# Expert results of a graph and mixture-of-experts kernel: plain scatters to a slot per token and rank, added in a last pass, in place of accumulating scatters

## The chip, the cores and the metric

One Trainium2 chip (trn2), one core. The metric is the device time of one execution in microseconds (us); lower is better.

## The reference

Two residual layers work on x, 10000 tokens of 128 numbers in float32.

```
x1  = x  + relu(adj @ (item_feat @ W_item.T + b_item) + layernorm(x) @ W_user.T + b_user)
out = x1 + ffn(layernorm(x1))
ffn: logits = xt @ Wr + br, over 8 experts; the 2 largest softmax probabilities, rescaled to sum 1
     y_e = gelu((LN(xt) * ln_g[e] + ln_b[e]) @ W1[e] + b1[e]) @ W2[e] + b2[e], H = 512
     out_token = sum over its 2 experts of weight * y_e
```

The matrix adj is 10000 by 10000 in float32, 400 MB. Each token thus has two expert results (rank 0 and rank 1), each weighted, and both are added to its row of x1.

## The kernel before

**Stage 1, the graph layer.** It runs over CH = 20 chunks of U = 512 tokens (the last has 288 rows, of which SKIP = 16 were already done). Per chunk adj comes in by six pieces (`load_adj`, queues of SP and ACT), VectorE transposes them, TensorE multiplies, and the result becomes `x1`, which SP stores in plain rows to `out` (step of SP, i == 2). For each token and each rank a row of 130 numbers goes to the region of its expert in the scratch tensor `region_dram` ("expert_regions"): the normalised token, the number of its row in `out` (column 128, from `place_f` and `place_last`, written in `dispatch_rows`) and its weight (column 129). GpSimd does this by plain indirect scatters (`dispatch`, L654), 8 for a chunk, 128 rows each.

**Between the stages** SP and ACT fill what is left of the regions' last tiles with padding rows (`fill_up`), whose place is one of 512 spare rows behind `out`, and VectorE makes a table of tiles (`table`): which expert and which rows of the scratch each of NT = 47 tiles of 512 rows has. VectorE and ScalarE prepare the experts' weights.

**Stage 2, the experts.** Every engine runs its own `tile` function over the 47 tiles, in order, and semaphores join them. Per tile k:

- SP (`load_tile`, L495) loads the tile's 512 rows to `xs` (260 KB, names `spare<-expert_regions` in the trace), two buffers.
- TensorE (`tile`, L855 to L886) does the up projection of tile k (12 matmuls, L867), turns tile k+1 (`turn_in`, 4 transposes, L384), does the down projection of tile k-1 (12 matmuls, L879) and turns tile k-2 back to rows (4 transposes, L390), which wait until VectorE has emptied the bank `ps_l` of the tile before.
- ScalarE applies gelu (L583), makes the rounded halves `x_hi` (L572) and `h_hi` (L589) and the result `yT` (L594).
- VectorE (`tile`, L1174) makes `x_lo` (L1162), copies the places and weights out of `xs` (L1165), copies the expert's weights (L1142, L1154), makes `h_lo` (L1180) and last `y_rows` of tile k-2: the result in `ps_l` times `weight_now` (L1188).
- GpSimd (`tile`, L712 to L729) copies the places and weights of the tile to `place_now` and `weight_now` (L720, L721) and sends `y_rows` with four indirect scatters of 128 rows of 512 bytes that add to `out` (L727, `compute_op=ALU.add`).

The order around the change is set by these waits. GpSimd's copies for tile k wait for all four scatters of tile k-2 to have landed, and its scatters of tile k for those of tile k-1, since two additions to one row must not meet:

```
if not k.fixed or k.c >= 1:
    wait_alone(pool, y_added, k.c * 64)
for t in range(4):
    pool.indirect_dma_start(
        out=out, out_offset=...place_now[:, k.s, t:t + 1]..., in_=y_rows[:, k.s, t, :],
        in_offset=None, compute_op=ALU.add).then_inc(y_added, 16)
```

VectorE's L1188 waits for `y_turned`, for `weight_now_ready` (so for GpSimd's L721, which stands behind the scatters of the tile before on GpSimd) and for the scatters that read the same half of `y_rows`. The kernel ends when the last scatter has landed.

Of the kernel before, what the change touches and what calls it, by code (L numbers as in the profile page):

```python
# [42 lines left out]
def graph_moe_kernel(nc, x, adj, item_feat, W_item, b_item, W_user, b_user,  # L43
# [33 lines left out]
    assert tuple(out.shape) == (N + U + SKIP, D)  # L77
    region_dram = nc.dram_tensor("expert_regions", [E * CAP + U, ROW], F32, kind="Internal").ap()

    with ExitStack() as ctx:  # L80
# [83 lines left out]
        weight_now = sb("weight_now", [P, 2, 4])  # L164
# [103 lines left out]
        place_now_ready = sem("place_now_ready")  # L268
        weight_now_ready = sem("weight_now_ready")
        y_added = sem("y_added")  # L270
        rest_zeroed = sem("rest_zeroed")
# [150 lines left out]
        def _(sp):  # L422
# [50 lines left out]
            sp.dma_start(out[N:N + U, :].rearrange("(t p) d -> p t d", p=P), fill[:, :, 0:D]).then_inc(rest_zeroed, 16)  # L473
            sp.dma_start(out[N + U:N + U + SKIP, :], fill[0:SKIP, 0, 0:D]).then_inc(rest_zeroed, 16)
# [416 lines left out]
        def _(dve):  # L891
# [101 lines left out]
            def dispatch_rows(k):  # L993
# [9 lines left out]
                for n in range(K):  # L1003
                    ins = dve.tensor_copy(rows[:, k.s, 0:T, n, D].bitcast(U32),
                                          (place_last if k.last else place_f)[:, 0:T])
                ins.then_inc(xn3_ready, 1)
# [209 lines left out]
```

## Time and profile before

| what | value |
|---|---|
| device time, median of 3 runs | 1955.09 us (1951.07 to 1961.04) |
| span of the profiled execution, first to last instruction | 1949.0 us |
| the runs' median above that span | 6.1 us |
| TensorE, VectorE, GpSimd, ScalarE busy | 89%, 76%, 69%, 31% of the span |
| stage 2 | from 1426 us to the end, some 523 us |

The three times are of runs beside the profiled one; of that one the span is what is known, so the sum below is made within the span and carried over with the 6.1 us. Busy is the time in which an engine executes; the slices of the page show how it is spread, the timeline shows single instructions, and "idle before" names what released the engine after a pause. L numbers are lines of the kernel before.

### The profile page before, as it was taken

To read this page: it belongs to the slowest core of one execution; us is meant where nothing else is said; L and a number is where in the kernel's file an instruction comes from. 1 tells how busy PE (TensorE), PEld (TensorE's weight loads), DVE (VectorE), ACT (ScalarE), POOL (GpSimd) and SP (SyncE) were. 2 spreads that over 40 slices of the span, in tenths; PEclk is the share of its full clock that TensorE was granted. 3 is DMA by queue.
4 is the path that set the end of the run, shared out by engine and by line. 5 is a ranking of instruction groups with operands and counts; after the bars stand their busy time and mean duration, and the time that the engine had idled before them with its cause. 6 is when DMAs were issued, how large, how long until landed. Compare 5 with 4: busy or idle time off the path is not lost.

```text
span 1949.0 us, 23956 instructions
## 1 busy us (share of the span) xinstructions
PE 1726.5 (89%) x6278; PEld 1087.3 (56%) x6278; DVE 1487.4 (76%) x2404; ACT 601.4 (31%) x549; POOL 1336.6 (69%) x1208
## 2 busy tenths in 40 slices
PE   2999999999999999999999999999677777777772
PEld 2655555555555555555555555556565555555551
DVE  0878899999989999999999999998765445444441
ACT  1322222222222212222222222122255555555550
POOL 0476667877786787677777867877726676666776
PEclk9999999999999999999999999999779888998885
DMA  9799999999999999999999999997544343333432
GB/s 224 240 322 321 325 315 309 334 332 300 325 338 322 317 324 332 314 313 331 332 312 315 332 322 321 317 333 218 147 76 52 47 54 51 47 52 48 52 40 26
DMA packets 365554, 459.69 MB, mean 236 GB/s; under 512 B 33736, under 2 KB 361984, under 8 KB 365504
## 3 DMA queue, kind: packets, MB, share of 16 engines
q1 hardware_dynamic: 196848, 231.95, 40.7%
q10 hardware_dynamic: 136528, 204.39, 32.6%
q0 software_dynamic: 32128, 22.76, 8.9%
q8 instruction: 23, 0.38, 0.1%
q14 instruction: 27, 0.22, 0.0%
HBM read 428.48 MB, written 30.52 MB: 236 GB/s over the span
## 4 chain that ended last, share of the span: by engine, by line
PE 39%; DVE 22%; POOL 14%; issue 13%; DMA 8%; ACTq 2%; POOLq 1%; ACT 0%; DVEq 0%; SPq 0%
PE bank L775 23%; DVE adjT L946 12%; POOL out_rows L727 11%; DMA out_rows<-spare,place_now 8%; PE bank L788 4%; PE bank L783 4%; PE bank L785 4%; DVE xn L934 4%; POOL expert_regions L654 1%; DVE rows L999 1%; POOL adj_rest L645 1%; DVE ln_stats L922 1%; ACTq L375 1%; PE bank L762 1%; PE bank L384 1%
## 5 line engine op out<-in xcount | busy, mean ns | idle before, releaser
L946 DVE STREAM_TRANSPOSE adjT<-nat 128x3328 f32<-128x3328 f32 x238 | 834.3, 3543 | 87.7 <-PE bank L788 87.7
L645 POOL TENSOR_TENSOR adj_rest<-adjT,adj_high 128x512 fp32r<-128x512 f32 (+1 forms) x600 | 732.8, 1254 | 214.1 <-ACT adj_high L547 214.1
L775 PE MATMUL bank<-adjT,h_rows 128*128 128x512 f32 (+1 forms) x1920 | 831.1, 586 | 2.5 <-DVE h_rows L917 1.8
L775 PEld LDWEIGHTS bank<-adjT,h_rows 128*128 128x128 f32 x1920 | 359.7, 191 | 414.9 <-issue 403.2
L547 ACT ACTIVATE adj_high<-adjT 128x2560 fp32r<-128x2560 f32 (+1 forms) x120 | 274.9, 2291 | 795.4 <-PE bank L788 795.4
L727 POOL DMA_INDIRECT out_rows<-spare,place_now x188 | 324.0, 1723 | 172.7 <-DMA out_rows<-spare,place_now 93.3
L783 PE MATMUL bank<-adj_high,h_high 128*128 128x512 f32 (+1 forms) x600 | 279.0, 465 | 0.0
L788 PE MATMUL bank<-adj_rest,h_high 128*128 128x512 f32 (+1 forms) x600 | 234.6, 391 | 3.2 <-POOL adj_rest L645 1.9
L785 PE MATMUL bank<-adj_high,h_rest 128*128 128x512 f32 (+1 forms) x600 | 231.6, 386 | 0.0
L1188 DVE TENSOR_TENSOR spare<-bank,weight_now 128x512 f32<-128x512 f32 x47 | 32.5, 692 | 247.4 <-POOL weight_now L721 234.0
L654 POOL DMA_INDIRECT expert_regions<-rows,dest x158 | 159.1, 1007 | 41.1 <-issue 40.0
L867 PE MATMUL bank<-x_hi,w1s 128*128 128x512 f32 x376 | 158.2, 488 | 4.7 <-DVE x_lo L1162 3.1
L583 ACT ACTIVATE nat<-bank,b1s 128x512 f32<-128x512 f32 x188 | 128.6, 689 | 44.8 <-PE bank L867 44.1
L390 PE MATMUL bank<-ident,adjT 128*128 128x128 f32 x188 | 35.1, 317 | 119.9 <-DVE spare L1188 119.9
L785 PEld LDWEIGHTS bank<-adj_high,h_rest 128*128 128x128 f32 x600 | 113.0, 188 | 46.3 <-issue 27.2
L783 PEld LDWEIGHTS bank<-adj_high,h_high 128*128 128x128 f32 x600 | 113.1, 188 | 46.1 <-issue 27.2
L788 PEld LDWEIGHTS bank<-adj_rest,h_high 128*128 128x128 f32 x600 | 112.7, 188 | 33.2 <-POOL adj_rest L645 10.2
L879 PE MATMUL bank<-h_hi,w2s 128*128 128x512 f32 x376 | 122.4, 407 | 3.9 <-DVE h_lo L1180 3.3
L632 POOL TENSOR_TENSOR ln_var_eps<-ln_mean_var,eps 128x4 f32<-128x4 f32 (+1 forms) x60 | 12.5, 208 | 155.5 <-DVE ln_mean_var L928 154.8
L867 PEld LDWEIGHTS bank<-x_hi,w1s 128*128 128x128 f32 x376 | 90.2, 240 | 33.6 <-issue 8.9
L1180 DVE TENSOR_TENSOR h_lo<-nat,h_hi 128x2048 fp32r<-128x2048 f32 x47 | 107.4, 2284 | 0.0
L390 PEld LDWEIGHTS bank<-ident,adjT 128*128 128x128 f32 x188 | 23.0, 158 | 138.5 <-issue 93.8
(141 smaller groups left out, 1606.4 us busy)
## 6 DMA issues: line engine op xcount, KB each, us to landing
nat<-in_adj SPq DMA_DIRECT2D x468, 416.0 KB, 7.8
nat<-in_adj ACTq DMA_DIRECT2D x468, 416.0 KB, 8.0
spare<-expert_regions SPq DMA_DIRECT2D x47, 260.0 KB, 2.9
xin<-in_x SPq DMA_DIRECT2D x19, 256.0 KB, 9.3
out_rows<-x SPq DMA_DIRECT2D x19, 256.0 KB, 11.1
out_rows<-spare,place_now POOLq DMA_INDIRECT x188, 3.4
h_rows<-in_L_gnn_item_feat ACTq DMA_DIRECT2D x4, 736.0 KB, 23.8
expert_regions<-rows,dest POOLq DMA_INDIRECT x158, 5.9
```

The source lines that it names most:

```text
L547: act.activation(adj_high[:, :, 0:k.n], adjT[:, i % TS, WHOLE:KP, 0:k.n], ACT.Copy).then_inc(adj_high_ready, 1)
L583: act.activation(h_full[:, k.s, m, :], bank[m][:], ACT.Gelu, bias=b1s[:, k.s, m:m + 1]).then_inc(gelu_ready, 1)
L645: pool.tensor_tensor(adj_rest[:, i % TS, WHOLE + j, 0:k.n], adjT[:, i % TS, WHOLE + j, 0:k.n], adj_high[:, j, 0:k.n].bitcast(F32), ALU.sub ...
L654: pool.indirect_dma_start(out=region_dram, out_offset=bass.IndirectOffsetOnAxis(ap=dest[0:m, k.s, n * 4 + t:n * 4 + t + 1], axis=0), in_=r ...
L727: pool.indirect_dma_start(out=out, out_offset=bass.IndirectOffsetOnAxis(ap=place_now[:, k.s, t:t + 1], axis=0), in_=y_rows[:, k.s, t, :], ...
L775: pe.matmul(acc[k.s][:, 0:k.n], h_rows[:, i * KP + j, :], adjT[:, i % TS, j, 0:k.n], start=(i == 0 and j == 0), stop=False)
L783: pe.matmul(acc[k.s][:, 0:k.n], h_high[:, i, j, :], adj_high[:, j, 0:k.n], start=False, stop=False)
L785: pe.matmul(acc[k.s][:, 0:k.n], h_rest[:, at, :], adj_high[:, j, 0:k.n], start=False, stop=False)
L788: ins = pe.matmul(acc[k.s][:, 0:k.n], h_high[:, i, j, :], adj_rest[:, i % TS, WHOLE + j, 0:k.n], start=False, stop=False)
L867: ins = pe.matmul(bank[m][:], w1s[:, k.s, w, m * P:(m + 1) * P], xp[:, k.s, :], start=(n == 0), stop=(n == 2))
L879: ins = pe.matmul(bank[5][:], w2s[:, b.s, w, m * D:(m + 1) * D], hp[:, b.s, m, :], start=(m == 0 and n == 0), stop=(m == HC - 1 and n == 2))
L946: dve.transpose(adjT[:, i % TS, :, a * BLK:b * BLK].rearrange("p k (r a) -> p r k a", a=BLK), nat[:, s, 0:b - a, :].rearrange("p r (k j) - ...
```

## The change

The places now count two slots for a token: `place_f` rises by 2 for a token, rank 1 takes place + 1 (`dispatch_rows`). A scratch tensor `y_slots` has a row for each, and 512 own rows for each tile's padding. `x1` goes to a scratch tensor `x1_kept` in place of `out`. GpSimd's four scatters of a tile write plainly to `y_slots` and wait for `y_rows_ready` alone; the waits on landed scatters and both GpSimd copies are gone. VectorE makes `place_now` itself, by two small instructions of 128x4 (`tile_shift` moves padding places to the tile's own rows), and takes the weights straight from `places`. SP, between the loads of tiles 1 and 2, brings all of `x1_kept` back to SBUF (7 transfers, 5.12 MB) into memory that stage 2 leaves free. When all scatters have landed, SP loads `y_slots` (10.24 MB, runs of up to 14 KB for a partition) in 6 parts and a rest, VectorE adds the two slots and x1 of each part, ACT's queue stores it to `out` (5.12 MB). The rows of zeros behind `out` are gone.

```diff
+    PADS = K * (N + SKIP)
+    HELD = N // P
+    FINAL = [14, 14, 14, 14, 13, 9]
+    x1_dram = nc.dram_tensor("x1_kept", [N, D], F32, kind="Internal").ap()
+    y_slots = nc.dram_tensor("y_slots", [PADS + NT * U, D], F32, kind="Internal").ap()
...
 # SP
-                    o = k2.rows(out[0:N, :])
+                    o = k2.rows(x1_dram)
...
-            sp.dma_start(out[N:N + U, :].rearrange("(t p) d -> p t d", p=P), fill[:, :, 0:D]).then_inc(rest_zeroed, 16)
-            sp.dma_start(out[N + U:N + U + SKIP, :], fill[0:SKIP, 0, 0:D]).then_inc(rest_zeroed, 16)
...
-            chunks(sp, load_tile, 2, 0, NT)
-
-            sp.wait_ge(y_added, NT * 64)
+            def bring_x1():
+
+                sp.wait_ge(logits_psum, CH)
+                sp.wait_ge(w_split, 1)
+                for n, m in enumerate(FINAL):
+                    sp.dma_start(x1_parts[n], x1_dram[0:HELD * P, :].rearrange("(p r) d -> p r d", r=HELD)
+                                 [:, FROM[n]:FROM[n] + m, :]).then_inc(x1_back, 16)
+                sp.dma_start(x1_odd, x1_dram[HELD * P:N, :]).then_inc(x1_back, 16)
+
+            load_tile(At(0, 0, 0))
+            load_tile(At(1, 1, 0))
+            bring_x1()
+            chunks(sp, lambda k: None if k.fixed and k.c < 2 else load_tile(k), 2, 0, NT)
+
+            for s in range(2):
+                sp.wait_ge(y_stored[s], (NT + 1 - s) // 2 * 64)
+            pairs = y_slots[0:K * HELD * P, :].rearrange("(p r n) d -> p r n d", r=HELD, n=K)
+            for n, m in enumerate(FINAL):
+                sp.dma_start(y_parts[n], pairs[:, FROM[n]:FROM[n] + m, :, :]).then_inc(y_back[n], 16)
...
 # ACT
+            for n, m in enumerate(FINAL):
+                act.wait_ge(sum_ready, n + 1)
+                act.dma_start(rows_out[:, FROM[n]:FROM[n] + m, :], x1_parts[n]).then_inc(out_stored, 16)
...
 # GpSimd
-                wait_alone(pool, places_ready, k.c + 1)
-                if not k.fixed or k.c >= 2:
-                    wait_alone(pool, y_rows_ready, k.c - 1)
-                if not k.fixed or k.c >= 2:
-                    wait_alone(pool, y_added, (k.c - 1) * 64)
-                pool.tensor_copy(place_now[:, k.s, :], pl[:, :, 0].bitcast(U32)).then_inc(place_now_ready, 1)
-                pool.tensor_copy(weight_now[:, k.s, :], pl[:, :, 1]).then_inc(weight_now_ready, 1)
-                wait_alone(pool, place_now_ready, k.c + 1)
                 wait_alone(pool, y_rows_ready, k.c + 1)
-                if not k.fixed or k.c >= 1:
-                    wait_alone(pool, y_added, k.c * 64)
                 for t in range(4):
                     pool.indirect_dma_start(
-                        out=out, out_offset=bass.IndirectOffsetOnAxis(ap=place_now[:, k.s, t:t + 1], axis=0),
-                        in_=y_rows[:, k.s, t, :], in_offset=None, compute_op=ALU.add).then_inc(y_added, 16)
+                        out=y_slots, out_offset=bass.IndirectOffsetOnAxis(ap=place_now[:, k.s, t:t + 1], axis=0),
+                        in_=y_rows[:, k.s, t, :], in_offset=None).then_inc(y_stored[k.s], 16)
...
 # VectorE, tile
-                    dve.wait_ge(y_turned, bb.c + 1)
-                    dve.wait_ge(weight_now_ready, bb.c + 1)
-                    after(dve, y_added, (bb.c - 1) * 64)
+                    wait_alone(dve, places_ready, bb.c + 1)
+                    if not bb.fixed or bb.c >= 2:
+                        wait_alone(dve, y_stored[bb.s], bb.before * 64)
...
+                    dve.scalar_tensor_tensor(out=pad_shift[:, bb.s, :], in0=pl[:, :, 0].bitcast(U32), scalar=float(PADS),
+                                             in1=shift.to_broadcast([P, 4]), op0=ALU.is_ge, op1=ALU.mult
+                                             ).then_inc(shift_ready, 1)
+                    wait_alone(dve, shift_ready, bb.c + 1)
+                    dve.tensor_tensor(place_now[:, bb.s, :], pl[:, :, 0].bitcast(U32), pad_shift[:, bb.s, :], ALU.add)
+                    wait_alone(dve, y_turned, bb.c + 1)
                     dve.tensor_tensor(y_rows[:, bb.s, :, :], ps_l[:].rearrange("p (t d) -> p t d", d=D),
-                                      weight_now[:, bb.s, :].unsqueeze(2).to_broadcast([P, 4, D]), ALU.mult
+                                      pl[:, :, 1].unsqueeze(2).to_broadcast([P, 4, D]), ALU.mult
                                       ).then_inc(y_rows_ready, 1)
...
+            for n, (x, y, loaded) in enumerate(whole):
+                dve.wait_ge(loaded, 16)
+                dve.tensor_tensor(y[:, :, 0, :], y[:, :, 0, :], y[:, :, 1, :], ALU.add).then_inc(slots_added, 1)
+                dve.wait_ge(slots_added, n + 1)
+                dve.tensor_tensor(x, x, y[:, :, 0, :], ALU.add).then_inc(sum_ready, 1)
```

The instruction rows of GpSimd for the last two tiles, before. The second row of each tile's scatters stands for the other three.

```order
L720 COPY place_now<-spare 128x4 [waits places_ready,y_rows_ready,y_added]
L721 COPY weight_now<-spare 128x4
L727 DMA out_rows<-spare,place_now 10528x128 [waits place_now_ready,y_rows_ready,y_added]
L727 DMA out_rows<-spare,place_now 10528x128 x3
L720 COPY place_now<-spare 128x4 [waits places_ready,y_rows_ready,y_added]
L721 COPY weight_now<-spare 128x4
L727 DMA out_rows<-spare,place_now 10528x128 [waits place_now_ready,y_rows_ready,y_added]
L727 DMA out_rows<-spare,place_now 10528x128 x3
```

And GpSimd for the last three tiles, now.

```order
L767 DMA y_slots<-spare,place_now 44096x128 [waits y_rows_ready]
L767 DMA y_slots<-spare,place_now 44096x128 x3
L767 DMA y_slots<-spare,place_now 44096x128 [waits y_rows_ready]
L767 DMA y_slots<-spare,place_now 44096x128 x3
L767 DMA y_slots<-spare,place_now 44096x128 [waits y_rows_ready]
L767 DMA y_slots<-spare,place_now 44096x128 x3
```

The two copies and the waits on `y_added` are gone; a tile's scatters follow those of the tile before at once.

VectorE at the end of one tile and the start of the next, before:

```order
L1180 TENSOR_TENSOR h_lo<-nat,h_hi 128x2048 [waits h_hi_ready]
L1129 TENSOR_LOAD tab_e
L1129 ISA x2
L1153 ISA [waits yT_ready]
L1153 COPY b2s<-spare 128x1
L1154 ISA
L1154 COPY w2s<-w_all 128x1024
L345 ISA [waits weight_now_ready,y_turned]
L1188 TENSOR_TENSOR spare<-bank,weight_now 128x512 [waits y_added]
L336 REGISTER_ALU
L336 COMPARE_AND_BRANCH
L1162 TENSOR_TENSOR x_lo<-bank,x_hi 128x512 [waits x_hi_ready]
```

And now:

```order
L1219 TENSOR_TENSOR h_lo<-nat,h_hi 128x2048 [waits h_hi_ready]
L1168 TENSOR_LOAD tab_e
L1168 ISA x2
L1192 ISA [waits yT_ready]
L1192 COPY b2s<-spare 128x1
L1193 ISA
L1193 COPY w2s<-w_all 128x1024
L1230 ISA [waits places_ready,y_stored1]
L1230 SCALAR_TENSOR_TENSOR pad_shift<-spare,tile_shift 128x4
L1234 TENSOR_TENSOR place_now<-spare,pad_shift 128x4 [waits shift_ready]
L1236 ISA [waits y_turned]
L1236 TENSOR_TENSOR spare<-bank,spare 128x512
```

Two small instructions came in ahead of `y_rows`, and its wait is for the tile's own half of the buffer, no longer for GpSimd's copy.

## Rows read from the trace of the kernel before

**Rows 1.** The page: TensorE's granted clock in 40 slices, in tenths.

```profile
PEclk9999999999999999999999999999779888998885
```

**Rows 2.** The chain of waits, about one tile: start, us, what.

```profile
1696.33 1.94 POOL out_rows L727
...
1698.58 1.54 POOL out_rows L727
...
1700.42 3.27 DMA out_rows<-spare,place_now
```

**Rows 3.** All scatters by line: L727, and L654 in stage 1.

```profile
L727 POOL DMA_INDIRECT out_rows<-spare,place_now x188: 1541/1543/3697, 1454.7 to 1942.3; - x188
DMA to landing us min/median/max: 3.2/3.4/5.5
...
L654 POOL DMA_INDIRECT expert_regions<-rows,dest x144: 954/960/1211, 287.0 to 1398.7; - x144
```

**Rows 4.** Groups by line, 1460 to 1880 us (VectorE's L1188).

```profile
L1188 DVE TENSOR_TENSOR spare<-bank,weight_now 128x512 f32<-128x512 f32 x40 | 27.7, 692 | 202.9 <-POOL weight_now L721 202.9
```

**Rows 5.** Timeline of TensorE, first tiles of stage 2: start, us, instruction.

```profile
1431.34 0.80 PE L867 MATMUL bank<-x_hi,w1s 128*128 128x512 f32 x1 [1.41 <-DVE x_lo L1162]
...
1435.78 0.60 PE L384 MATMUL bank<-ident,spare 128*128 128x128 f32 x4
1438.05 0.50 PE L867 MATMUL bank<-x_hi,w1s 128*128 128x512 f32 x1 [1.67 <-DVE x_lo L1162]
...
1440.92 0.60 PE L384 MATMUL bank<-ident,spare 128*128 128x128 f32 x4
...
1444.39 0.39 PE L867 MATMUL bank<-x_hi,w1s 128*128 128x512 f32 x1
...
1450.68 0.49 PE L867 MATMUL bank<-x_hi,w1s 128*128 128x512 f32 x1
...
1457.10 0.48 PE L867 MATMUL bank<-x_hi,w1s 128*128 128x512 f32 x1
```

**Rows 6.** Timeline of VectorE, one tile there.

```profile
1448.52 0.69 DVE L1162 TENSOR_TENSOR x_lo<-bank,x_hi 128x512 fp32r<-128x512 f32 x1 [1.43 <-ACT x_hi L572]
...
1449.64 0.69 DVE L1142 CAST w1s<-w_all 128x1024 fp32r x1 [0.34 <-issue]
...
1450.33 2.29 DVE L1180 TENSOR_TENSOR h_lo<-nat,h_hi 128x2048 fp32r<-128x2048 f32 x1
...
1453.20 0.69 DVE L1188 TENSOR_TENSOR spare<-bank,weight_now 128x512 f32<-128x512 f32 x1
1454.96 0.69 DVE L1162 TENSOR_TENSOR x_lo<-bank,x_hi 128x512 fp32r<-128x512 f32 x1 [1.07 <-ACT x_hi L572]
```

**Rows 7.** Timeline between the stages: a long VectorE instruction, and a GpSimd scatter.

```profile
1412.56 4.43 DVE L1115 TENSOR_TENSOR w_all<-nat,w_all 128x4096 fp32r<-128x4096 f32 x1
...
1413.50 4.32 POOL L654 DMA_INDIRECT expert_regions<-rows,dest  x1 [0.30 <-issue]
```

**Rows 8.** Windows: start:end, busy of PE, PEld, DVE, ACT, POOL, then PEclk, DMA share, GB/s.

```profile
10.00:25.00 15.00, 0.00 (x0) 0.00 (x0) 0.00 (x0) 0.00 (x0) 0.00 (x0) 1.00 1.17 226
100.00:1300.00 1200.00, 1197.53 (x3985) 686.82 (x3984) 1097.57 (x1671) 279.79 (x161) 878.37 (x787) 1.00 1.02 322
1437.00:1463.00 26.00, 24.91 (x120) 20.34 (x120) 18.63 (x30) 23.91 (x29) 7.04 (x6) 1.00 0.27 50
1463.00:1880.00 417.00, 314.75 (x1282) 239.38 (x1280) 199.92 (x320) 229.24 (x281) 287.41 (x238) 0.89 0.39 51
```

**Rows 9.** SP's queue: the load of tile 1, and all loads' median us to landing.

```profile
1427.09 0.40 SPq L495 DMA_DIRECT2D spare<-expert_regions  x1
...
spare<-expert_regions SPq DMA_DIRECT2D x47, 260.0 KB, 2.9
```

**Rows 10.** Timeline of GpSimd: the last scatter.

```profile
1942.31 1.54 POOL L727 DMA_INDIRECT out_rows<-spare,place_now  x1 [0.30 <-issue]
```

More of the change, by code:

```diff
@@ L76, in graph_moe_kernel @@
     SKIP = LAST * U - START_LAST
-    assert tuple(out.shape) == (N + U + SKIP, D)
+    assert tuple(out.shape) == (N, D)
+    PADS = K * (N + SKIP)
+    HELD = N // P
+    FINAL = [14, 14, 14, 14, 13, 9]
+    FROM = [sum(FINAL[:n]) for n in range(len(FINAL))]
+    assert sum(FINAL) == HELD
     region_dram = nc.dram_tensor("expert_regions", [E * CAP + U, ROW], F32, kind="Internal").ap()
+    x1_dram = nc.dram_tensor("x1_kept", [N, D], F32, kind="Internal").ap()
+    y_slots = nc.dram_tensor("y_slots", [PADS + NT * U, D], F32, kind="Internal").ap()
     with ExitStack() as ctx:
@@ L114, in graph_moe_kernel @@
         xn2T = sb("xn2T", [P, U])
+        small_end = nc.sbuf_base
         ident = sb("ident", [P, P])
@@ L163, in graph_moe_kernel @@
         place_now = sb("place_now", [P, 2, 4], U32)
-        weight_now = sb("weight_now", [P, 2, 4])
+        pad_shift = sb("pad_shift", [P, 2, 4])
+        tile_shift = sb("tile_shift", [P, NT])
         b1s = sb("b1s", [P, 2, HC])
@@ L195, in graph_moe_kernel @@
         fill = spare[:, 3600:3600 + 4 * ROW].rearrange("p (t r) -> p t r", r=ROW)
+        x1_near = placed("x1_near", [P, 32, D], nat_at + EH * 4, F32)
+        x1_far = placed("x1_far", [P, sum(FINAL[2:]), D], small_at, F32)
+        y_near = placed("y_near", [P, sum(FINAL[:3]), K, D], adjT_at, F32)
+        y_far = placed("y_far", [P, sum(FINAL[3:]) + 1, K, D], h_at, F32)
+        assert FROM[2] + 1 <= 32 and small_at + sum(FINAL[2:]) * D * 4 <= small_end
+        assert sum(FINAL[:3]) * K * D <= TS * KP * U and (sum(FINAL[3:]) + 1) * K <= KT + 1
+        x1_parts = [x1_near[:, FROM[n]:FROM[n] + m, :] if n < 2 else x1_far[:, FROM[n] - FROM[2]:FROM[n] - FROM[2] + m, :]
+                    for n, m in enumerate(FINAL)]
+        y_parts = [y_near[:, FROM[n]:FROM[n] + m, :, :] if n < 3 else y_far[:, FROM[n] - FROM[3]:FROM[n] - FROM[3] + m, :, :]
+                   for n, m in enumerate(FINAL)]
+        x1_odd = x1_near[0:N - HELD * P, FROM[2], :]
+        y_odd = y_far[0:N - HELD * P, sum(FINAL[3:]), :, :]
         cols = spare[:, 4160:4160 + E * (HC + 1)].rearrange("p (e c) -> p e c", e=E)
@@ L267, in graph_moe_kernel @@
         y_rows_ready = sem("y_rows_ready")
[L268 to L271, printed above, removed]
+        y_stored = [sem(f"y_stored{s}") for s in range(2)]
+        shift_ready = sem("shift_ready")
+        x1_back = sem("x1_back")
+        y_back = [sem(f"y_back{n}") for n in range(len(FINAL) + 1)]
+        slots_added = sem("slots_added")
+        sum_ready = sem("sum_ready")
+        out_stored = sem("out_stored")
         w_hi = sem("w_hi")
@@ L596, in _ @@
             chunks(act, tile, 4, 1, NT)
+            rows_out = out[0:HELD * P, :].rearrange("(p r) d -> p r d", r=HELD)
+            for n, m in enumerate(FINAL):
+                act.wait_ge(sum_ready, n + 1)
+                act.dma_start(rows_out[:, FROM[n]:FROM[n] + m, :], x1_parts[n]).then_inc(out_stored, 16)
+            act.wait_ge(sum_ready, len(FINAL) + 1)
+            act.dma_start(out[HELD * P:N, :], x1_odd).then_inc(out_stored, 16)
         @block.gpsimd
@@ L1002, in dispatch_rows @@
                 T = len(k.tiles())
[L1003 to L1006, printed above, removed]
+                place = (place_last if k.last else place_f)[:, 0:T]
+                dve.tensor_copy(rows[:, k.s, 0:T, 0, D].bitcast(U32), place)
+                dve.tensor_scalar(rows[:, k.s, 0:T, 1, D].bitcast(U32), place, 1.0, None, ALU.add).then_inc(xn3_ready, 1)
                 dve.wait_ge(xn3_ready, k.c + 1)
-                dve.tensor_scalar(place_f[:], place_f[:], float(U), None, ALU.add).then_inc(place_next, 1)
+                dve.tensor_scalar(place_f[:], place_f[:], float(K * U), None, ALU.add).then_inc(place_next, 1)
             def route_top(k):
@@ L1183, in tile @@
                 if not k.fixed or bb.c >= 0:
-                    dve.wait_ge(y_turned, bb.c + 1)
-                    dve.wait_ge(weight_now_ready, bb.c + 1)
-                    after(dve, y_added, (bb.c - 1) * 64)
+                    wait_alone(dve, places_ready, bb.c + 1)
+                    if not bb.fixed or bb.c >= 2:
+                        wait_alone(dve, y_stored[bb.s], bb.before * 64)
+                    pl = (places[:, bb.c, :, :] if bb.fixed else
+                          places[:, bass.ds(bb.c, 1), :, :].rearrange("p a t c -> p (a t) c"))
@@ new lines, in tile @@
+                    shift = tile_shift[:, bb.c:bb.c + 1] if bb.fixed else tile_shift[:, bass.ds(bb.c, 1)]
+                    dve.scalar_tensor_tensor(out=pad_shift[:, bb.s, :], in0=pl[:, :, 0].bitcast(U32), scalar=float(PADS),
[3 more added lines that the diff above has]
+                    dve.tensor_tensor(place_now[:, bb.s, :], pl[:, :, 0].bitcast(U32), pad_shift[:, bb.s, :], ALU.add)
@@ new lines, in _ @@
+            whole = [(x, y, y_back[n]) for n, (x, y) in enumerate(zip(x1_parts, y_parts))]
+            for n, (x, y, loaded) in enumerate(whole):
[3 more added lines that the diff above has]
+                dve.tensor_tensor(x, x, y[:, :, 0, :], ALU.add).then_inc(sum_ready, 1)
+            dve.wait_ge(y_back[-1], 16)
+            dve.tensor_tensor(y_odd[:, 0, :], y_odd[:, 0, :], y_odd[:, 1, :], ALU.add).then_inc(slots_added, 1)
@@ L1195 @@
+            dve.wait_ge(slots_added, len(FINAL) + 1)
+            dve.tensor_tensor(x1_odd, x1_odd, y_odd[:, 0, :], ALU.add).then_inc(sum_ready, 1)
 _INS = ['x', 'adj', 'L0_gnn_item_feat', 'L0_gnn_W_item', 'L0_gnn_b_item', 'L0_gnn_W_user', 'L0_gnn_b_user',
@@ L1210 @@
     n, d = arrays["in_x"].shape
-    res = nc.dram_tensor("out_rows", [n + 512 + 16, d], F32, kind="ExternalOutput").ap()
+    res = nc.dram_tensor("out_rows", [n, d], F32, kind="ExternalOutput").ap()
     graph_moe_kernel(nc, *args, res)
     r = run_bass_kernel_spmd(nc, [arrays], core_ids=[0])
-    return r.results[0]["out_rows"][0:n]
+    return r.results[0]["out_rows"]
```

21 lines of the change are left out of this document (13 added, 8 removed).

## The prediction

> **What bounds the kernel now.** I read the page first, then windows, the chain of waits and the timeline of stage 2. Stage 1 is bound by TensorE (1197.5 of 1200 us busy, DMA share 1.02) [rows 8]. The change leaves its work alone, so I price it at zero: x1 is stored in other memory with the same transfers. Stage 2 is another matter: from 1463 to 1880 us TensorE is busy 314.8 of 417 us, at a mean clock of 0.89 [rows 8], and the granted clock dips only there [rows 1]. The chain shows why: scatter, scatter, then 3.27 us until the fourth has landed, then the next tile's first scatter [rows 2]. The 188 scatters run from 1454.7 to 1942.3 us [rows 3]: 487.6 / 187 x 4 = 10.43 us for a tile. TensorE waits behind VectorE's L1188, which waits 202.9 us in 40 tiles for GpSimd's copy of the weights [rows 4], and that copy stands behind the scatters.
>
> What comes next in line is seen at the start of stage 2, where no scatter holds anything yet: up projections start at 1444.39, 1450.68 and 1457.10 us [rows 5], a pitch of 6.42 us with the clock at 1.00 [rows 8]. That is TensorE without a pause.
>
> **The new pitch, engine by engine.** TensorE: 6.42 us, as above. VectorE: from one `x_lo` to the end of `y_rows` it needs 1453.89 - 1448.52 = 5.37 us, and then idles 1.07 us for ScalarE [rows 6]. Two instructions of 128x4 and their waits come in; the trace has none of this kind, the nearest, also small, stands between the L1142 and L1162 rows: 1449.64 - 1448.52 - 0.69 = 0.43 us for a small copy, a register load and a start [rows 6]. I take 0.5 for the pair (between 0.3 and 0.8), so VectorE needs 5.9 of 6.42 us. The cover is TensorE; it is gone at 1.0 us. ScalarE's work is unchanged and fits, since the pitch of 6.42 was made with it.
>
> GpSimd: a plain scatter takes 0.96 us (144 of them, 954 to 1211 ns), an adding one at least 1.54 [rows 3], and 0.30 us of start lies between two [rows 7]. Nothing plain from `y_rows` in 512-byte rows is in the trace; the bounds are 0.96 (plain, 520-byte rows) and 1.54 (same rows, adding). I take 0.96, since GpSimd's work for it is that of the plain one: 4 x 1.26 = 5.04 us a tile. To that come stalls. The scatter at 1413.50 us lasted 4.32 us, until 0.83 us after the end of VectorE's L1115 [rows 7], which began before it: a scatter seems to need something in its first 0.13 us that such a VectorE instruction holds. The 1.94 us scatter at 1696.33 [rows 2] is the small case. In a tile of 6.42 us the holders would be L1142, L1180 and L1154, from 1.1 to 4.8 us after `x_lo` with short gaps (0.69 + 2.29 + 0.69) [rows 6]. Walking four scatters through that: one begins in the gap at 1.8, the next is held to 4.1, then 5.36 and 6.62, and the next would be due at 7.88, within 0.33 us of the gap at 8.2. Four just fit into 6.42. So I take **6.42 us** for the pitch, with GpSimd nearly as late; the range is 6.42 to 5.04 + 3.67 = 8.7 (every held microsecond lost).
>
> The skill's page SBUF — State Buffer (SBUF: two separate sides) says that VectorE and GpSimd share a port pair as an exclusive lock, and that a locked-out GpSimd cannot write descriptors until VectorE's instruction ends. This is the Trainium skill's rule against this change, as closer tiles leave less free time; the trace agrees in the 4.32 us. The same page adds about 115 ns after the end, against the row's 0.83, which has the scatter's own work in it; by either the sum stays.
>
> **Start of stage 2.** SP now issues x1's 5.12 MB after tile 1's load (1427.09 us [rows 9]), and tile 2's load comes behind them in one queue. The rate: 512-byte runs reach 226 GB/s and 1664-byte runs 322 with the DMA engines full [rows 8]. That is 36.2 and 82.7 ns for a run on 16 engines, or 0.0404 ns a byte above a fixed part, which would make 376 to 384 GB/s for runs of 7 and 14 KB. Bounds 322 and 384; I take 350. So x1 takes 14.6 us, tile 2's rows land at about 1427.5 + 14.6 + 0.8 + 2.1 = 1445.0, where TensorE turned them at 1440.92 [rows 5]: 4.1 us late, 3 to 5.7 by the bounds. A pause costs clock: tile 0's 12 matmuls and start took 1435.78 - 1431.34 = 4.4 us after a pause, tile 1's 1440.92 - 1438.05 = 2.9 [rows 5]. With 1.4 for that, 5.5 us in all: the up projection of tile 2 starts at 1449.9.
>
> **Drain.** After tile 46's up projection starts, at T: 2.7 up, 0.9 last gelu, 1.9 `h_hi`, 2.3 `h_lo`, 2.8 down, 0.7 `yT`, 0.6 turning, 0.7 `y_rows`, about 1.2 for handing on: `y_rows` of the last tile at T + 13.8. That of tile 45 is ready at T + 12.4, and 8 scatters run from there, the last beginning at 12.4 + 7 x 1.26 = 21.2 and landing 3.3 later [rows 2]: T + 24.5.
>
> **Last pass.** 10.24 MB in, 5.12 out: 15.36 MB / 350 GB/s = 43.9 us (40.0 to 47.7), stores beside loads. Ahead of it 2.1 us until the first bytes (2.9 to landing less 0.8 for 260 KB [rows 9]), behind it two additions of 9 x 128 numbers on VectorE, 2 x 1.29 by L1180's 2.29 for 2048 [rows 6], 0.3 between, and 2.1 for the last store: 51.0. VectorE's other additions, 2 us each for 14 slots, hide under 5 to 8 us of transfers a part; without that cover all would be 23 us.
>
> The Trainium skill's page DMA: Bandwidth & Descriptors (Bandwidth) has 425 GB/s for 16 MB alone; by it the pass would be 7.8 us and the start 2.6 us shorter, 1807. The full rate in the rows is 322 with shorter runs.
>
> **Sum.** T = 1449.9 + 44 x 6.42 = 1732.4; + 24.5 = 1756.9; + 51.0 = 1807.9; + 3.4 from last landing to the end of the span (1949.0 - 1942.31 - 3.3 [rows 10]) = 1811.3, against a span of 1949.0. The median of the runs lies 6.1 us over that span: **1817**, 7% less. The zero rows saved and the added GpSimd constant are one instruction or two each, hidden in stage 1: nothing. This forecast's own range is 1803 to 1833.
>
> **The rivals.**
> *GpSimd becomes the bound.* If the gap before L1180 can't be used, a fourth scatter is late each tile and the pitch goes to between 6.8 and 5.04 + 2.29 = 7.3. For it: the slack of 0.33 us. Against: VectorE then idles and frees gaps. At 7.05: 44 x 0.63 = 28 more, 1845.
> *The scatter's price is not that of adding.* If 1.54 stays, 4 x 1.84 + 1.03 of holding = 8.4, +87, and +4 in the drain: 1908. For it: no plain scatter in this stage was seen. Against: 0.96 in 144 cases [rows 3].
> *The last pass runs as short runs do,* 226 GB/s: 68.0 us, +24: 1841. Against: its runs are 7 and 14 KB.
> *Slower: the pitch doesn't fall.* VectorE's wait for the half of `y_rows` (`y_stored`) would take the place of the copy's. Its scatters must have landed two tiles on: 2 x 6.42 = 12.8 us against 3 x 1.26 + 3.3 = 7.1, so this needs plain landings of over 9 us (3.4 now [rows 3]). At 10.43 the start, the drain and the last pass are paid for nothing: 1817 + 44 x 4.01 = 1993. It decides from a pitch of 9.77 on, where 1817 + 44 x 3.35 is 0.5% over 1955. A clock at half through stage 2 would end there as well; the clock was 1.00 where TensorE had no pause [rows 8].
>
> **How the numbers follow.** Forecast 0.62, GpSimd bound 0.22, adding price 0.08, short-run rate 0.05, slower 0.03. A measurement of this kernel can tell 0.5% (10 us) from no change. The range 1800 to 1860 holds the first, second and fourth but for their edges, a little over 0.8. Faster 0.96, same 0.01, slower 0.03.
>
> **What would show it.** Up projections 6.4 us apart and clock 1.00 in stage 2; scatters at 0.96 with single ones up to 3 us that end just after an L1180; TensorE waiting some 4 us for tile 2's rows; 7 + 7 transfers at 350 GB/s; a last pass of 51 us after the last landing. Wrong would be: a pitch over 6.7, GpSimd without idle time, scatters of 1.54, or a last pass over 58 us.

## The result and the profile after

The changed kernel takes 1804.73 us (median of 5 runs, 1797.68 to 1807.12) against 1955.09 (by now of 5 runs too, between the same two ends); the ratio is 0.9227, 95% interval 0.9214 to 0.924. The forecast was 1817. The profiled execution took 1797.68 us over a span of 1795.9, against 1949.0 before.

Windows of the changed kernel: start:end, busy of PE, PEld, DVE, ACT, POOL, then PEclk, DMA share, GB/s.

```profile
1463.00:1700.00 237.00, 237.00 (x1183) 195.26 (x1182) 198.06 (x370) 209.94 (x260) 182.60 (x147) 1.00 0.30 82
...
1755.00:1765.00 10.00, 0.00 (x0) 0.00 (x0) 1.90 (x1) 0.00 (x0) 0.00 (x0) 0.50 0.79 312
1765.00:1775.00 10.00, 0.00 (x0) 0.00 (x0) 9.03 (x6) 0.00 (x0) 0.00 (x0) 0.50 1.00 410
1775.00:1785.00 10.00, 0.00 (x0) 0.00 (x0) 5.48 (x4) 0.00 (x0) 0.00 (x0) 0.50 1.01 423
1785.00:1796.00 11.00, 0.00 (x0) 0.00 (x0) 6.76 (x6) 0.00 (x0) 0.00 (x0) 0.50 0.87 362
```

The reader sees two things. In stage 2 TensorE now is busy 237.00 of 237 us at a clock of 1.00, where it had 314.8 of 417 at 0.89 [rows 8]. In the last pass the transfers run at 410 to 423 GB/s. All scatters of the changed kernel, by their line, and what GpSimd waited for (us, times):

```profile
L767 POOL DMA_INDIRECT y_slots<-spare,place_now x188: 952/959/2597, 1456.8 to 1754.0; - x188
its engine sat idle before it (us, times) until:
  issue: 65.0, 183
  DVE spare L1236: 38.2, 5
...
DMA to landing us min/median/max: 2.2/2.3/4.3
```

The median is 0.96 us where the adding ones had 1.54 [rows 3]; they land in 2.3 us, before in 3.4. The change by its three stretches, from these rows and [rows 3, 9, 10]:

| stretch | before, us | after, us |
|---|---|---|
| SP's first tile load (1425.90; now 1424.72) to first scatter | 28.8 | 32.1 |
| first to last scatter | 487.6 | 297.2 |
| last scatter to the end of the span | 6.7 | 41.9 |
| sum | 523.1 | 371.2 |

So 190.4 us were won in the pitch, 35.2 paid at the end and 3.3 at the start. Stage 1 is as it was (its windows show 323 GB/s and TensorE busy 1198.8 of 1200 us).

The chain of waits, 1440 to 1795 us, by line, names GpSimd:

```profile
by line: POOL y_slots L767 49.0%; issue 26.2%; DMA y_far<-y_slots 8.6%; PE bank L919 3.9%; DMA spare<-expert_regions 3.3%; PE bank L907 3.1%; DMA y_slots<-spare,place_now 2.5%; DVE spare L1236 0.8%; PE bank L410 0.7%; SPq L539 0.6%; PE bank
```

TensorE has no pause, and yet the end hangs on GpSimd. The timeline of one tile shows how (start, us, instruction):

```profile
1573.60 0.87 DVE L1181 CAST w1s<-w_all 128x1024 fp32r x1 [0.64 <-issue]
1574.28 1.01 POOL L767 DMA_INDIRECT y_slots<-spare,place_now  x1 [0.30 <-issue]
...
1574.46 2.28 DVE L1219 TENSOR_TENSOR h_lo<-nat,h_hi 128x2048 fp32r<-128x2048 f32 x1
1575.60 1.97 POOL L767 DMA_INDIRECT y_slots<-spare,place_now  x1 [0.30 <-issue]
...
1577.87 0.96 POOL L767 DMA_INDIRECT y_slots<-spare,place_now  x1 [0.30 <-issue]
...
1577.97 0.69 DVE L1236 TENSOR_TENSOR spare<-bank,spare 128x512 f32<-128x512 f32 x1
...
1579.45 0.96 POOL L767 DMA_INDIRECT y_slots<-spare,place_now  x1 [0.62 <-issue]
...
1640.36 1.38 POOL L767 DMA_INDIRECT y_slots<-spare,place_now  x1 [2.21 <-issue]
```

The scatter that begins at 1575.60 while `h_lo` runs (until 1576.74) lasts 1.97 us and ends 0.83 us after it, the same 0.83 as at L1115 [rows 7]. In the whole stage 44 of the 188 scatters are held like this: they begin while `h_lo` runs and end 0.83 to 0.85 us after it. The others here take 0.96 to 1.01. With that, four scatters and their starts nearly fill the tile.

The 0.62 us before 1579.45 is a wait for `y_rows`, though the profile calls it issue: L1236, which makes `y_rows`, ends at 1578.66, and from the second to the 29th tile the first scatter always begins 0.79 or 0.80 us after that end. So far GpSimd keeps up. At 1640.36 it begins a scatter after a pause of 2.21 us, whose reason the profile does not show. From then on a tile's first scatter comes 1.74 us or more after `y_rows`, 2.8 at the end: the slack of a tile is too small to make that good.

### The profile page after: what moved, and what is told of

It reads as the page before. It is cut to its first block, busy times and chain, and to the rows that moved or that the text cites. A ratio compares the mean times of both kernels' runs of the same rounds, so it can differ in the third digit from the quotient of the medians.

```text
span 1795.9 us, 23813 instructions
## 1 busy us (share of the span) xinstructions
PE 1663.3 (93%) x6278; PEld 1056.1 (59%) x6278; DVE 1525.3 (85%) x2512; ACT 600.0 (33%) x549; POOL 1228.4 (68%) x1115
## 4 chain that ended last, share of the span: by engine, by line
PE 43%; DVE 24%; issue 13%; POOL 13%; DMA 4%; ACTq 2%; SPq 1%; DVEq 0%; ACT 0%; POOLq 0%
PE bank L815 25%; DVE adjT L986 13%; POOL y_slots L767 10%; PE bank L828 4%; PE bank L823 4%; PE bank L825 4%; DVE xn L974 4%; DMA y_far<-y_slots 2%; POOL expert_regions L705 2%; DVE rows L1039 1%; DVE ln_stats L962 1%; ACTq L401 1%; PE bank L802 1%; POOL adj_rest L696 1%; PE bank L410 1%
## 5 line engine op out<-in xcount | busy, mean ns | idle before, releaser
L767 POOL DMA_INDIRECT y_slots<-spare,place_now x188 | 231.3, 1231 | 103.1 <-issue 65.0
L907 PE MATMUL bank<-x_hi,w1s 128*128 128x512 f32 x376 | 130.9, 409 | 2.9 <-DVE x_lo L1201 2.9
L683 POOL TENSOR_TENSOR ln_var_eps<-ln_mean_var,eps 128x4 f32<-128x4 f32 (+1 forms) x60 | 12.4, 207 | 154.1 <-DVE ln_mean_var L968 153.4
L632 ACT ACTIVATE h_hi<-nat 128x2048 fp32r<-128x2048 f32 x47 | 90.1, 1917 | 0.0
L580 ACT ACTIVATE gT<-bank,bu_col 128x512 f32<-128x512 f32 (+1 forms) x20 | 13.6, 678 | 210.1 <-PE bank L878 210.1
L907 PEld LDWEIGHTS bank<-x_hi,w1s 128*128 128x128 f32 x376 | 71.8, 191 | 18.6 <-DVE x_lo L1201 3.5
L919 PEld LDWEIGHTS bank<-h_hi,w2s 128*128 128x128 f32 x376 | 67.2, 189 | 14.2 <-issue 2.2
```

What stands on the lines that cost most here:

```text
L767: pool.indirect_dma_start(out=y_slots, out_offset=bass.IndirectOffsetOnAxis(ap=place_now[:, k.s, t:t + 1], axis=0), in_=y_rows[:, k.s, t, ...
L907: ins = pe.matmul(bank[m][:], w1s[:, k.s, w, m * P:(m + 1) * P], xp[:, k.s, :], start=(n == 0), stop=(n == 2))
L919: ins = pe.matmul(bank[5][:], w2s[:, b.s, w, m * D:(m + 1) * D], hp[:, b.s, m, :], start=(m == 0 and n == 0), stop=(m == HC - 1 and n == 2))
```

## The experiments

"Stage 2" below is the time from SP's first tile load to the end of the span, since the start of stage 2 moves by up to 9 us between executions for reasons outside the change. "Pitch" is the first to the last scatter by 187 / 4. The changed kernel's own stage 2 was 371.2 us in one profile and 373.8 in another (e8), so a difference of 2 or 3 us between single profiles says little. e2's device time holds the zeros that it writes, e1's output lacks the sums, and e3 and e5 leave out one product.

| run | device time, us | stage 2, us | pitch, us | scatter median / longest, us |
|---|---|---|---|---|
| before | 1955.09 | 523.1 | 10.43 | 1.54 / 3.70 |
| changed kernel | 1804.73 | 371.2 | 6.36 | 0.96 / 2.60 |
| e1 before, plain | 1868.93 | 433.8 | 8.49 | 0.96 / 2.75 |
| e2 after, adding | 1986.89 | 488.4 | 8.84 | 1.56 / 3.36 |
| e3 less TensorE | 1822.44 | 390.3 | 6.70 | 0.96 / 2.74 |
| e4 `h_lo` in 4 | 1803.97 | 369.4 | 6.32 | 0.97 / 1.52 |
| e5 e3 and e4 | 1791.89 | 356.8 | 6.06 | 0.96 / 1.51 |
| e6 x1 spread | 1801.38 | 370.3 | 6.38 | 0.96 / 3.05 |
| e7 runs of 2 KB | 1811.65 | 376.6 | 6.39 | 0.96 / 3.06 |
| e8 changed kernel again | 1801.81 | 373.8 | 6.38 | 0.96 / 3.05 |
| e9 runs of 512 B | 1813.92 | 384.2 | 6.38 | 0.96 / 3.06 |
| e10 all three | 1794.07 | 367.5 | 6.32 | 0.97 / 1.50 |

**The price of adding, and the wait.** e1 is the kernel before, e2 the changed one:

```diff
 # e1
-                        in_=y_rows[:, k.s, t, :], in_offset=None, compute_op=ALU.add).then_inc(y_added, 16)
+                        in_=y_rows[:, k.s, t, :], in_offset=None).then_inc(y_added, 16)
 # e2, and zeros from fill to all of y_slots between the stages
-                        in_=y_rows[:, k.s, t, :], in_offset=None).then_inc(y_stored[k.s], 16)
+                        in_=y_rows[:, k.s, t, :], in_offset=None, compute_op=ALU.add).then_inc(y_stored[k.s], 16)
```

> The kernel before with plain scatters in place of adding ones, all its waits kept (the output is then without the sums: each write replaces the row). Theory (most of the old pitch of 10.43 us a tile is the price of adding, the rest the wait on landing): scatters of 0.96 in place of 1.54 take 4 x 0.58 = 2.3 us off, landing at 2.3 in place of 3.3 takes 1.0 off, so the pitch is about 7.1 us and the time about 1955 - 46 x 3.3 = 1803 us. Rival (the waits are what costs): scatters stay near 1.5 or the pitch stays over 9 us, time over 1890 us.

> The changed kernel with adding scatters into y_slots, which SP fills with zeros between the stages (22.6 MB more, some 60 us there; so only stage 2's pitch is read). No wait on landing beyond the changed kernel's. Theory: scatters go back to 1.54 us, four take 7.36 us plus about 1.0 in which VectorE holds them, so the pitch goes from 6.41 to about 8.4 us, with GpSimd never idle and TensorE waiting for y_rows. Rival (adding is dear only through its waits): the pitch stays under 6.8.

e1 has the 0.96 us, but a pitch of 8.49 in place of 7.1. Its timeline shows what the expectation left out:

```profile
1660.17 1.07 POOL L727 DMA_INDIRECT out_rows<-spare,place_now  x1 [1.88 <-DMA out_rows<-spare,place_now]
...
1661.10 2.28 DVE L1180 TENSOR_TENSOR h_lo<-nat,h_hi 128x2048 fp32r<-128x2048 f32 x1
1661.54 2.68 POOL L727 DMA_INDIRECT out_rows<-spare,place_now  x1 [0.30 <-issue]
...
1664.53 0.96 POOL L727 DMA_INDIRECT out_rows<-spare,place_now  x1 [0.30 <-issue]
1665.79 0.96 POOL L727 DMA_INDIRECT out_rows<-spare,place_now  x1 [0.30 <-issue]
```

The wait for landing lines the tile up so that a scatter, nearly always the second, meets `h_lo` in 43 of 47 tiles, in turn 0.44 and 1.17 us after its start, and is held: 2.68 us here, 1.94 to 2.75 in all. So plain scatters alone bring 10.43 to 8.49. In e2 the scatters take 1.55 us or up to 3.36 beside `h_lo`, GpSimd is the bound and TensorE is busy 279.8 of 340 us: the pitch is 8.84 where 8.4 was expected. Neither part alone is the change: the cheaper scatter gives 1.9 us a tile, the dropped waits and copies 1.6, both together 4.1 (10.43 to 6.36). For e1 both rivals' bounds missed (neither scatters of 1.5 nor a pitch over 9), and so did mine by 1.4 us.

**What sets 6.4 us.** e3 and e4, and e5 with both:

```diff
 # e3, TensorE's down projection
-                        for n, (w, hp) in enumerate([(0, h_hi), (1, h_hi), (0, h_lo)]):
+                        for n, (w, hp) in enumerate([(0, h_hi), (0, h_lo)]):
 # e4, VectorE
-                    dve.tensor_tensor(h_lo[:, k.s, :, :], h_full[:, k.s, :, :], h_hi[:, k.s, :, :].bitcast(F32),
-                                      ALU.subtract).then_inc(h_lo_ready, 1)
+                    for m in range(HC):
+                        ins = dve.tensor_tensor(h_lo[:, k.s, m, :], h_full[:, k.s, m, :],
+                                                h_hi[:, k.s, m, :].bitcast(F32), ALU.subtract)
+                    ins.then_inc(h_lo_ready, 1)
```

> The changed kernel without the product of h_hi and the low half of w2 (4 of 24 large matmuls a tile left out, 0.9 us of TensorE). It asks what sets the pitch of 6.41 us, where TensorE and GpSimd were both without idle time. Theory (TensorE sets it, VectorE is next at 5.9 to 6.1, GpSimd is held only as long as VectorE leaves it no room): the pitch falls to about 6.1 us, 44 x 0.3 = 13 us less in all. Rival (GpSimd, held by VectorE's instructions, is the bound itself): the pitch stays at 6.4 us and TensorE idles some 0.9 us a tile.

> The changed kernel with VectorE's h_lo (one instruction of 2048 numbers, 2.28 us) as four of 512. Theory (a scatter that begins while VectorE runs an instruction with both inputs in SBUF is held to its end): the scatters of 1.97 and 2.56 us are gone, the longest is about 1.5, GpSimd idles between tiles, its backlog of two tiles at the end goes, and the time from the last up projection to the last landing falls from 27.8 to about 24.5 us, 3 us less in all at an unchanged pitch of 6.41. Rival (the long scatters come from something else, the queue or the transfers): they stay, and nothing moves.

> The changed kernel with both edits: the product of h_hi and the low half of w2 left out, and h_lo in four instructions. With the first alone the pitch rose from 6.41 to 6.70 us. Theory (a shorter tile let GpSimd's scatter always begin just inside h_lo and be held 1.7 us, so GpSimd became the bound; in pieces of 0.6 us it can't be held so long): the pitch falls under 6.41, to 6.0 to 6.2 us (VectorE's 5.9 to 6.1 or ScalarE's 6.0), no scatter over 1.6 us, 10 to 18 us less than the changed kernel in stage 2. Rival (the rise came from TensorE's shorter work itself, such as its clock or ScalarE's order): the pitch stays at 6.6 to 6.8 us.

e3 went further than its rival: with less work for TensorE the kernel became slower, stage 2 by 19 us (371.2 to 390.3), the pitch 6.70. My theory for it fell. Two pieces of its timeline:

```profile
1608.06 2.29 DVE L1219 TENSOR_TENSOR h_lo<-nat,h_hi 128x2048 fp32r<-128x2048 f32 x1
1608.49 2.68 POOL L767 DMA_INDIRECT y_slots<-spare,place_now  x1 [0.30 <-issue]
...
1613.68 2.28 DVE L1219 TENSOR_TENSOR h_lo<-nat,h_hi 128x2048 fp32r<-128x2048 f32 x1
1614.11 2.68 POOL L767 DMA_INDIRECT y_slots<-spare,place_now  x1 [0.30 <-issue]
...
1618.34 0.21 DVE L1230 SCALAR_TENSOR_TENSOR pad_shift<-spare,tile_shift 128x4 f32 x1 [1.72 <-DMA y_slots<-spare,place_now]
```

In 34 tiles a scatter begins 0.43 to 0.45 us into `h_lo` and loses 1.7 us, where the changed kernel's mostly began 1.14 us into it and lost 1.0. Added up, the scatters last 75 us longer than at their median, against 51 in the changed kernel. GpSimd falls behind, and in every second tile VectorE then waits some 1.7 us for landed scatters. e4 takes the cause away: the longest scatter is 1.52 us in place of 2.60, the 51 us become 11, and GpSimd waits for VectorE 90.0 us in all, where it was 38.2. From the last up projection to the last landing it takes 26.3 us, less than the 27.8 of the changed kernel, but 24.5 was expected. TensorE still has no pause, so the time hardly moves: stage 2 is 1.8 us shorter where 3 was expected, less than the two profiles of the changed kernel differ by. e5 settles it: with both edits the pitch is 6.06 and stage 2 is 356.8 us, 33.5 less than in e3. All scatters of e5:

```profile
L767 POOL DMA_INDIRECT y_slots<-spare,place_now x188: 955/962/1511, 1464.7 to 1748.1; - x188
```

What sets 6.06 is open: from 1480 to 1700 us TensorE is busy 207.3, ScalarE 201.3 and VectorE 196.8 of 220 us.

So at 6.4 us two bounds stand side by side: TensorE's 6.42, and GpSimd's four scatters, which fit into it only as long as `h_lo` holds one of them by no more than about a microsecond.

The Trainium skill's page SBUF — State Buffer (SBUF: two separate sides) has it that a GpSimd instruction that reads SBUF and a VectorE instruction with two SBUF inputs exclude each other on a shared port pair, for the whole instruction. The trace agrees on one side: four short instructions in place of one end the long scatters (2.60 to 1.52 us). It differs on the other: `h_lo` at 1574.46 begins 0.18 us into a scatter of 1.01 us and takes its usual 2.28 us.

**The wait for tile 2's rows.** e6:

```diff
-            bring_x1()
-            chunks(sp, lambda k: None if k.fixed and k.c < 2 else load_tile(k), 2, 0, NT)
+            sp.dma_start(x1_odd, x1_dram[HELD * P:N, :]).then_inc(x1_back, 16)
+            chunks(sp, lambda k: None if k.fixed and k.c < 2 else load_and_bring(k), 2 + len(FINAL), 0, NT)
```

> The changed kernel with x1 brought back one part behind each of the loads of tiles 2 to 7, in place of all between tiles 1 and 2. Theory (tile 2's rows came 3.1 us late because 5.12 MB were ahead of them in SP's queue): TensorE has no wait for them, and from SP's first tile load to the end it takes 368 us in place of 371.2. Rival (the pause cost nothing, since GpSimd's backlog sets the end): under 1 us less.

The changed kernel's TensorE, and the same in its second profile (e8):

```profile
1442.83 0.66 PE L410 MATMUL bank<-ident,spare 128*128 128x128 f32 x4 [2.18 <-DMA spare<-expert_regions]
```

```profile
1445.15 0.66 PE L410 MATMUL bank<-ident,spare 128*128 128x128 f32 x4 [2.92 <-DMA spare<-expert_regions]
```

In e6 this wait is gone, and tile 2 is turned 15.9 us after SP's first load in place of 18.1 and 17.9. Stage 2 is 370.3 us where 368 was expected: 0.9 us less than one profile of the changed kernel and 3.5 less than the other. Its parts say more. From SP's first load to the up projection of tile 2 it takes 21.4 and 22.7 us in the changed kernel's two profiles, 19.3 in e6 and 19.5 in e10, and the 44 tiles after that take 6.42 us each in all four. So the wait is worth some 2.1 or 3.4 us at tile 46. The two values differ by the clock: in e8 the granted clock is 0.53 from 1447 to 1450 us, behind the pause of 2.92 us, where the first profile has 1.00 behind its pause of 2.18. From the up projection of tile 46 to the end the first profile takes 67.5 us, e6 68.6 and e8 68.7, which hides 1.1 us of the gain against the first.

**The rate of the last pass.** e7 and e9 load the same 10.24 MB in shorter runs:

```diff
 # e7
+                for r in range(0, m, 2):
+                    w = min(2, m - r)
+                    sp.dma_start(y_parts[n][:, r:r + w, :, :], pairs[:, FROM[n] + r:FROM[n] + r + w, :, :]
+                                 ).then_inc(y_back[n], 16)
 # e9
+                for q in range(K):
+                    sp.dma_start(y_parts[n][:, :, q, :], pairs[:, FROM[n]:FROM[n] + m, q, :]).then_inc(y_back[n], 16)
```

> The changed kernel with y_slots loaded in 40 transfers of 2 slots in place of 6 of 9 to 14, so that a partition's run is 2 KB in place of up to 14 KB; all else the same. Theory (stage 1's 322 GB/s against the last pass's 410 to 423 is a matter of run length): 10.24 MB at some 340 to 350 GB/s, the last pass takes 44 to 46 us in place of 39.7. Rival (stage 1 is slower for another reason, such as two queues or the transfers into 4 buffers): 40 us, no more than 1 us longer.

> The changed kernel with y_slots loaded rank by rank: 12 transfers of 512-byte runs in place of 6 of up to 14 KB, same bytes. Theory (short runs are what holds the start of the kernel at 226 GB/s): 10.24 MB at some 226 to 240 GB/s is 43 to 45 us, and with the stores the last pass takes 54 to 60 us in place of 39.7. Rival (the start is slow for its shape, 32 partitions a transfer, and not for its runs; 2 KB runs had still reached 392 to 408 GB/s): the last pass stays under 46 us.

Windows of e7 in its last pass, and of e9 in its own:

```profile
1773.60:1783.60 10.00, 0.00 (x0) 0.00 (x0) 7.75 (x4) 0.00 (x0) 0.00 (x0) 0.50 1.04 392
1783.60:1793.60 10.00, 0.00 (x0) 0.00 (x0) 5.68 (x3) 0.00 (x0) 0.00 (x0) 0.50 1.04 408
```

```profile
1768.40:1778.40 10.00, 0.00 (x0) 0.00 (x0) 6.61 (x4) 0.00 (x0) 0.00 (x0) 0.50 1.19 304
1778.40:1788.40 10.00, 0.00 (x0) 0.00 (x0) 5.54 (x3) 0.00 (x0) 0.00 (x0) 0.50 1.11 344
```

From the last landing (2.2 us after the last scatter) to the end it is 39.7 us in the changed kernel, 44.2 in e7, 51.8 in e9. So run length matters at 512 bytes (12 us). e7's 44.2 us lie in the expected 44 to 46, but by luck: that was worked out from 340 to 350 GB/s, and runs of 2 KB still move 392 to 408 with the stores beside them. At 402, 15.36 MB take 38.2 us against 37.0 at 415, so the rate is little of the 4.5 us; the rest lies in the head and the tail of 40 transfers, which was not taken apart.

Stage 1's 322 GB/s with 1664-byte runs [rows 8] needs another reason. What SP's queue waits for in the changed kernel from 100 to 1300 us (us in total, times, longest), and a window of the kernel before:

```profile
SPq L392 <- DVE adjT L986: 953.2, 217, 8.8
```

```profile
80.00:90.00 10.00, 9.01 (x29) 4.54 (x28) 8.96 (x4) 2.82 (x2) 8.35 (x8) 1.00 1.06 365
```

SP waits 953 of 1200 us for VectorE to free a buffer of adj, no engine waits for adj's rows in this stretch, and stage 1's traffic reaches 365 GB/s elsewhere. So 322 is the pace at which TensorE and VectorE take the rows, and no limit of such runs. That the DMA engines show as full there (share 1.02) did not mean that they could move no more. e9's 51.8 us lie between both of its expectations.

**All three.** e10 has e4, e6 and, in the last pass:

```diff
-    FINAL = [14, 14, 14, 14, 13, 9]
+    FINAL = [15, 15, 14, 15, 14, 5]
```

> The changed kernel again, for comparison on the same chip: ratio 0.922 to 0.925.

> h_lo in four instructions, x1 spread over the loads of tiles 2 to 7, and the last pass in parts of 15, 15, 14, 15, 14 and 5 slots in place of 14, 14, 14, 14, 13 and 9. By theory 2 us from the backlog of GpSimd, 2 to 3 from tile 2's wait, under 1 from the last part: stage 2 takes 366 us in place of 371 to 374, the ratio to the kernel before is 0.920 to 0.922 where the changed kernel has 0.924. Rival (these pauses are given back elsewhere): no difference from 0.924.

e8 gives 1801.81 us, ratio 0.9239 (0.9226 to 0.9251); e10 1794.07 us, ratio 0.921 (0.9198 to 0.9223), stage 2 367.5 us. The two intervals just don't meet; the gain is about 0.3%. The expected 366 us and 0.920 to 0.922 are met but for 1.5 us. Its chain of waits, 1440 to 1793 us, by line, shows the bound moved to where it was thought to be:

```profile
by line: PE bank L911 30.7%; PE bank L923 30.6%; DMA y_far<-y_slots 7.8%; issue 5.9%; PE bank L410 4.7%; PE bank L416 4.7%; POOL y_slots L771 4.3%; DVE h_lo L1224 2.0%; DVEq L1172 1.3%; DMA y_slots<-spare,place_now 1.3%; DVE w2s L1197 0.9%;
```

## Why the prediction was right, and where not

The direction and the size (7% forecast, 7.7% measured) are right, and 1804.73 lies in the range. By the terms of the sum:

| term | forecast, us | measured, us | from |
|---|---|---|---|
| up projection of tile 2 | 1449.9 | 1446.1 | timeline |
| 44 tiles | 282.5 (6.42 each) | 282.3 (1728.42 - 1446.08) | timeline |
| from there to the last landing | 24.5 | 27.8 | last scatter 1754.00 + 2.2 |
| last landing to the end of the span | 54.4 (51.0 + 3.4) | 39.7 | span 1795.9 |
| sum, the span | 1811.3 | 1795.9 | |
| the runs' median over the span | 6.1 | 8.8 | 1804.73 - 1795.9 |

- **The pitch** was the step that carried the forecast, and it held to 0.01 us. That four scatters just fit beside TensorE held too, but not quite as it was walked through. There is no gap before `h_lo`: in [rows 6] L1142 ends at 1450.33, where L1180 begins, and in the changed kernel a scatter gets in at this seam (1574.28, 1.01 us). The held scatter was also given its whole 0.96 us after `h_lo`, not the 0.83 of [rows 7], which would make the slack 0.46 us. One sign of being wrong did show, GpSimd without idle time: apart from starts it waits 38.2 us, 36.4 of them ahead of its first scatter. e3 shows how near the first rival, GpSimd as the bound, was; its condition is the place of `h_lo` in the tile rather than a gap before it.
- **The scatter's price** of 0.96 us held, and 1.54 with adding came back in e2.
- **The start** was 3.8 us too late: 1.2 of it is stage 1, which ended earlier in this execution; the rest is a wait of 2.18 us in place of 4.1, since x1 came in at about 408 GB/s and not 350, and the clock, which stayed at 1.00 from 1441 to 1447 us where 1.4 us was set aside for its loss. In e8 it was lost (0.53 from 1447 to 1450 us), and tile 2 began 1.4 us later after the first load. The bounds of the wait, 3 to 5.7, come out as 2.7 to 5.4 by the prediction's own rates.
- **The drain** was 3.3 us too short. The last scatter begins 25.6 us after T where 21.2 was forecast, and lands after 2.2 in place of 3.3. e4, where GpSimd came to the drain without arrears, divides the 4.4: there the last scatter begins at T + 24.1. So 1.5 us are arrears, which follow from "nearly as late" and were left out of the sum. The other 2.9 are four scatters that the sum forgot: it let those of tile 45 begin at T + 12.4, but in e4 tile 44's `y_rows` is ready at T + 9.3 and its own four scatters hold GpSimd until T + 14.9. That VectorE then waits for landed scatters (3.7 and 3.9 us in the changed kernel's drain) cost nothing, as GpSimd had no gap.
- **The last pass was the mis-sized term**: 54.4 against 39.7 us, nearly the whole error of 15.4 in the span. 350 GB/s was chosen between stage 1's 322 and the 384 of a line through 512 and 1664-byte runs (386 by its own figures), but the transfers move 410 to 423: 15.36 MB / 415 = 37.0 us in place of 43.9. Both the bound and the line took 322 for what full DMA engines can move, and it was stage 1's pace. The 3.4 us between the last landing and the end are 0.4 now: the last store lands at 1795.53. Before, SP had its end at 1945.86 and GpSimd, whose last scatter had begun 3.6 us earlier, came to the program's end at 1948.85; now that lies under the last pass. That it is GpSimd's own closing is read from this order and was not tested. The rest, some 4 us, is that head and tail lie partly beside the stream: the last part of `y_slots` lands at 1789.68, and from there to 1795.9 the transfers still move 315 GB/s. The Trainium skill's page DMA: Bandwidth & Descriptors (Bandwidth) has 425 GB/s for 16 MB loaded by GpSimd's queue; the trace agrees within 4% in the full windows (410, 423), here with stores beside the loads.
- **The 6.1 us** between span and median were read as something that lies around every execution. The profiled execution's own time is only 1.8 us over its span (1797.68 and 1795.9); the rest is that executions differ. Before, the span of 1949.0 fits the fastest run, 1951.07, in the same way. So the median gave back 2.7 us of the error in the span, and the start and the drain had nearly made up for each other: that 1817 is as near as 0.7% is in part luck.

The slower rival, the wait for landed scatters in place of the old one, did not come in the changed kernel before its drain. It did come in e3 (some 1.7 us in every second tile) and in e2, where VectorE waits 107.2 us for it in 340 us.

## What to carry to other kernels

An adding scatter costs twice: its own price on GpSimd, and the order that it forces; price both, since here each alone gave under half of the gain. When the bound that is removed leaves two engines side by side, the sum of their times is no guide: look where the long VectorE instructions fall against GpSimd's scatters, and cut them up, before taking work from another engine. For a last pass of large transfers take the rate from large transfers, not from a stage in which the engines set the pace, and ask of each term at the end whether the new pass covers it.

## What the runs showed of the hardware

- A 128-row scatter of 512-byte rows takes GpSimd 0.96 us plain and 1.54 adding, and lands after 2.3 and 3.4 us (medians).
- A plain scatter that begins while VectorE runs a long instruction from SBUF to SBUF ends 0.83 to 0.86 us after it: 4.32, 2.68 and 1.97 us by where it began. An adding one ends 1.42 to 1.46 us after it (kernel before and e2).
- VectorE's L1236, which reads one input from PSUM, does not hold a scatter: the one at 1731.52 us begins 0.11 us into its 0.69 and takes 0.96.
- Taking 4 of 24 large matmuls from each tile made stage 2 slower by 19 us; with `h_lo` in four pieces the same cut made it 14.4 us faster than the changed kernel.
- Loads into SBUF in runs of up to 14 KB with stores beside them move 410 to 423 GB/s, 392 to 408 with the loads in 2 KB runs, 304 to 344 in 512-byte runs.
